# One transformer layer on one core: differences of the rotation on GpSimd, values projected in the opening, a later pause in the attention, and experts' results added to x by accumulating transfers

## The edit

- The subtraction of the rotation's two products moves from DVE to POOL for pairs 1 to 13, and stands between the scatters of the normalized rows (`turn_before`). Pair 0 and the late pairs stay on DVE.
- The values of tiles 0 to 23 are projected after the opening's transposes into the scores' banks and copied by ACT into a new tile `early`; the projection leaves the steps up to the pause. ACT spreads them after the softmax's exponential.
- The pause moves from step 22 to step 26, so that 14 pairs are rotated ahead of it and 2 among the experts.
- PE no longer waits for the gate's weights ahead of the first transposes.
- `token_results` is laid out so that one partition's tiles are neighbours. GpSimd adds kept outputs of tiles 0 to 21 to `acc` between the experts' scatters; after them 14 accumulating transfers, two per group of tiles, add the results straight onto `acc`. The second of a group waits for the first. One sum on GpSimd is left, for tiles 22 to 27.

```diff
@@ GpSimd: scatter of the rows
+            def turn(pair):
+                pool.wait_ge(prod_done, pair + 1)
+                pool.wait_ge(sines_done, pair + 1)
+                wait_from(pool, s_done, 2 * (pair - 1))
+                pool.tensor_tensor(rot_of(pair), rp[:, 0, :, :], rp[:, 1, :, :], ALU.subtract).then_inc(rot_done, 1)
+            turn(1)
...
                 for t in range(h * TILES // 2, (h + 1) * TILES // 2):
+                    for pair in range(2, LATE_PAIR):
+                        if turn_before(pair) == k * TILES + t:
+                            turn(pair)
                     pool.indirect_dma_start(xg_dram, bass.IndirectOffsetOnAxis(ap=pos[:, k, t:t + 1], axis=0),
                                             xn[:, t, :], None).then_inc(scattered[h], 16)
...
@@ GpSimd: results
-            for a, g in enumerate(ADD_ORDER):
-                ts = slice(GROUPS[g], GROUPS[g + 1])
-                pool.wait_ge(got_in[g], 32)
-                pool.tensor_tensor(got[1][:, ts, :], got[0][:, ts, :], got[1][:, ts, :], ALU.add).then_inc(part_done, 1)
...
-                pool.tensor_tensor(acc[:, ts, :], acc[:, ts, :], got[1][:, ts, :], ALU.add).then_inc(tile_done, 1)
+                if m % 3 == 2 and m // 3 < ADDED_EARLY:
+                    t = m // 3
+                    pool.wait_ge(o_kept, t + 1)
+                    pool.tensor_tensor(acc[:, t:t + 1, :], acc[:, t:t + 1, :], kept(slice(t, t + 1)), ALU.add).then_inc(added_early, 1)
...
+            y_t = y_dram.rearrange("(k p t) c -> k p t c", k=TOP_K, p=P)
+            for k in range(TOP_K):
+                for g in ADD_ORDER:
+                    ts = slice(GROUPS[g], GROUPS[g + 1])
+                    wait_from(pool, got_in[g], 16 * k)
+                    pool.dma_start(acc[:, ts, :], y_t[k][:, ts, :], accum_op=ALU.add).then_inc(got_in[g], 16)
+            ts = slice(ADDED_EARLY, KEPT)
+            pool.wait_ge(o_kept, KEPT)
+            pool.wait_ge(got_in[FIRST_ADDED - 1], 16 * TOP_K)
+            pool.tensor_tensor(acc[:, ts, :], acc[:, ts, :], kept(ts), ALU.add).then_inc(kept_added, 1)
@@ PE
             pe.wait_ge(consts_in, 16)
-            pe.wait_ge(gate_in, 32)
...
+                if g == 1:
+                    pe.wait_ge(gate_in, 32)
...
+            def early_values(batches):
+                for b in batches:
+                    wait_from(pe, early_ready, b - NG + 1)
+                    for u in range(4):
+                        t = 4 * b + u
+                        mm = pe.matmul(s_ps[:, b % NG, u * P:(u + 1) * P], xnT[:, t * P:(t + 1) * P], wv[:, :],
+                                       start=True, stop=True)
+                    mm.then_inc(early_done, 1)
+            early_values(range(NG))
@@ ACT
+            def keep_early(batches):
+                for b in batches:
+                    act.wait_ge(early_done, b + 1)
+                    act.copy(early[:, 4 * b:4 * (b + 1), :], s_ps[:, b % NG, :].rearrange("p (u c) -> p u c", u=4)
+                             ).then_inc(early_ready, 1)
@@ DVE
-                if 0 < pair < LATE_PAIR:
-                    ins = dve.tensor_tensor(rot_of(pair), rp[:, 0, :, :], rp[:, 1, :, :], ALU.subtract)
@@ sizes
-EXPERTS_BEHIND = 22
+EXPERTS_BEHIND = 26
+EARLY = 24
+def turn_before(pair):
+    return 2 if pair == 2 else 8 + 28 * (pair - 3) // 5
-GROUPS = (0, 8, 16, 24, 28, 30, 31, TILES)
+GROUPS = (0, 4, 12, 22, 28, 30, 31, TILES)
 FIRST_ADDED = 4
+ADDED_EARLY = GROUPS[FIRST_ADDED - 1]
 KEPT = GROUPS[FIRST_ADDED]
 ADD_ORDER = (0, 1, 4, 5, 6, 2, 3)
```

More of the change, by code:

```diff
@@ L87, in constants @@
     for c in range(TOP_K):
-        k[:, K_TOKEN + c * TILES:K_TOKEN + (c + 1) * TILES] = c * TOKENS + np.arange(TILES)[None, :] * P + row[:, None]
+        k[:, K_TOKEN + c * TILES:K_TOKEN + (c + 1) * TILES] = c * TOKENS + np.arange(TILES)[None, :] + row[:, None] * TILES
     return k
@@ L112, in build @@
         wp = sb("wp", [P, P])
+        early = sb("early_values", [P, EARLY, C])
         raw = sb("raw_weights", [P, 5, P])
@@ L174, in build @@
         ys = sb("ys", [P, RING, P])
-        got = [xn[:, :, 0:C], wall[:, :, :].rearrange("p e w -> p (e w)")[:, 0:TILES * C].rearrange("p (t c) -> p t c", c=C)]
         v_ps = ctx.enter_context(nc.psum_tensor("v_ps", [P, 4, P], F32))
@@ L205, in build @@
         wqks_ready, sqk_done = sem("wqks_ready"), sem("sqk_done")
+        early_done, early_ready = sem("early_done"), sem("early_ready")
         qk_done, sines_done, prod_done, sw_done, rot_done, km_ready = (
@@ L209, in build @@
             sem("v_done"), sem("vbd_ready"), sem("s_done"), sem("max_done"), sem("sub_done"))
+        added_early = sem("added_early")
         rsum_done, o_kept, kept_added = sem("rsum_done"), sem("o_kept"), sem("kept_added")
@@ L220, in build @@
         got_in = [sem(f"got_in{g}") for g in range(len(GROUPS) - 1)]
-        part_done, tile_done, out_done = sem("part_done"), sem("tile_done"), sem("out_done")
+        out_done = sem("out_done")
         lg_ps = y_ps[:, :, :].rearrange("p a c -> p (a c)")
@@ L315, in _ @@
                 load_slots(q)
[L318 to L321, removed]
-                ts = slice(GROUPS[g], GROUPS[g + 1])
-                for k in range(TOP_K):
-                    sp.dma_start(got[k][:, ts, :], y_t[k][:, ts, :]).then_inc(got_in[g], 16)
             for g in range(len(GROUPS) - 1):
                 ts = slice(GROUPS[g], GROUPS[g + 1])
-                if g < FIRST_ADDED:
-                    sp.wait_ge(tile_done, ADD_ORDER.index(g) + 1)
+                if g < FIRST_ADDED - 1:
+                    sp.wait_ge(got_in[g], 16 * TOP_K)
+                elif g == FIRST_ADDED - 1:
+                    sp.wait_ge(kept_added, 1)
                 else:
@@ L389, in _ @@
                 scatter(1, h)
+            for pair in range(2, LATE_PAIR):
+                if turn_before(pair) >= TOP_K * TILES:
+                    turn(pair)
             for m in range(SLOT_TILES):
@@ L397, in _ @@
                                         oob_is_err=False).then_inc(res_out[w], 16)
-            for a, g in enumerate(ADD_ORDER):
-                ts = slice(GROUPS[g], GROUPS[g + 1])
-                pool.wait_ge(got_in[g], 32)
-                pool.tensor_tensor(got[1][:, ts, :], got[0][:, ts, :], got[1][:, ts, :], ALU.add).then_inc(part_done, 1)
[L404 to L409, removed]
-                pool.tensor_tensor(acc[:, ts, :], acc[:, ts, :], got[1][:, ts, :], ALU.add).then_inc(tile_done, 1)
+                if m % 3 == 2 and m // 3 < ADDED_EARLY:
+                    t = m // 3
+                    pool.wait_ge(o_kept, t + 1)
+                    pool.tensor_tensor(acc[:, t:t + 1, :], acc[:, t:t + 1, :], kept(slice(t, t + 1)), ALU.add).then_inc(added_early, 1)
+            pool.wait_ge(added_early, ADDED_EARLY)
+            pool.wait_ge(added_early, ADDED_EARLY)
+            for r in range(RING):
+                pool.wait_ge(res_out[r], 16 * ((SLOT_TILES - 1 - r) // RING + 1))
+            y_t = y_dram.rearrange("(k p t) c -> k p t c", k=TOP_K, p=P)
[8 more added lines that the diff above has]
+            pool.tensor_tensor(acc[:, ts, :], acc[:, ts, :], kept(ts), ALU.add).then_inc(kept_added, 1)
         @block.tensor
@@ L419, in project @@
                 if pair < LATE_PAIR:
-                    wait_from(pe, vbd_ready, 2 * pair - 4)
                     wait_from(pe, sines_done, pair)
@@ L431, in project_swapped @@
             def project_swapped(pair):
-                wait_from(pe, vbd_ready, 2 * pair - 3)
                 pe.wait_ge(prod_done, pair + 1)
@@ L470, in _ @@
                     project(0)
+            def early_values(batches):
[7 more added lines that the diff above has]
+            early_values(range(NG))
             def route_counts(k):
                 if k == -1:
+                    early_values(range(NG, EARLY // 4))
                     pe.wait_ge(route, ROUTE_BOTH)
@@ L484, in project_values @@
             def project_values(n):
[L486 to L490, removed]
+                pe.wait_ge(vbd_ready, n - 2)
+                pe.wait_ge(prod_done, LATE_PAIR)
+                pe.wait_ge(sines_done, LATE_PAIR)
                 if n == EXPERTS_BEHIND + 1:
@@ L495, in project_values, with project_output @@
                 pe.matmul(v_ps[:, 0, :], xnT[:, (n - 2) * P:(n - 1) * P], wv[:, :], start=True, stop=True).then_inc(v_done, 1)
+            def project_output(n):
+                pe.wait_ge(yT_ready, n - 3)
+                if n == EXPERTS_BEHIND + 1:
+                    pe.wait_ge(biased, SLOT_TILES - 1)
+                pe.matmul(y_ps[:, 2, :], yT[:, n % 2, :], wp[:, :], start=True, stop=True).then_inc(o_done, 1)
             def scores(m):
@@ L517, in attention @@
                             pe.wait_ge(prod_done, TILES // 2)
+                        if n == 1:
+                            pe.wait_ge(early_ready, EARLY // 4)
                         scores(n - 1).then_inc(s_done, 1)
                 if part == 1:
```

(44 more changed lines are left out.)

## What the kernel has to compute

```python
x  = L0_attn_x                                  # (2, 2048, 128)
xn = layernorm(x)
# attention: 16 heads of 8 channels, in chunks of 64 tokens, rotary positions
q, k, v = split(xn @ w_attn.T)
q, k = apply_rope(q, cos, sin), apply_rope(k, cos, sin)
p = softmax(q @ k.T / sqrt(8))                  # inside each chunk of 64 tokens
attn = (p @ v) @ w_proj.T
# experts: 8, top 2 of each token, softmax of the two gate values as weights
h   = gelu(xn @ W1[e] + b1[e])                  # 128 -> 512
ffn = sum over the token's 2 experts of weight * (h @ W2[e] + b2[e])
out = x + attn + ffn
```

## The kernel as it stood

| | |
|---|---|
| time, median of 3 runs | 332.8 us (332.55 to 337.44) |
| profiled execution, its own time / its span | 334.76 us / 333.0 us |
| busy: PE, DVE, ACT, POOL | 291.8 (88%), 266.9 (80%), 209.1 (63%), 184.7 (55%) us |
| opening, up to the first scores' softmax | 0 to 41.5 us |
| attention up to the pause | to about 145 us |
| experts (first and last matmul of the hidden layer's line L601 or L610) | 145.3 to 283.1 us |
| rest of the attention, sums and stores | to 333.0 us |
| loads of `token_results` begin | 288.0 us |
| GB/s of slices 36 and 37 of 40 (291 to 308 us), with those loads | 239 and 264 |

### Profiler output for the unedited kernel

The page is one execution under the profiler, slowest core; times in us unless marked ns, Lnnn a source line. Parts: engine busy times, 40 slices in busy tenths (PEclk is TensorE's granted clock), DMA queues, the critical chain, the costliest instruction groups (busy, mean ns, idle before and its releaser), DMA issues.

```text
span 333.0 us, 10419 instructions
## 1 busy us (share of the span) xinstructions
PE 291.8 (88%) x3852; PEld 252.0 (76%) x3852; DVE 266.9 (80%) x535; ACT 209.1 (63%) x648; POOL 184.7 (55%) x177
## 2 busy tenths in 40 slices
PE   0694759999999999789999999999999999888883
PEld 0673446767766667579999999999999999766662
DVE  4869799999999999987767769659666663999683
ACT  3761134665555666666776767767777778777460
POOL 1530006777777777105665655766656665349990
PEclk9999657999999999999999999999999999999798
DMA  7999994111111111501222222222222201299222
GB/s 208 273 190 180 225 314 123 57 59 51 58 51 50 51 51 59 141 6 42 71 62 65 65 70 67 76 60 64 74 56 72 72 27 40 66 239 264 72 67 63
DMA packets 47537, 32.48 MB, mean 98 GB/s; under 512 B 3786, under 2 KB 44269, under 8 KB 47488
## 3 DMA queue, kind: packets, MB, share of 16 engines
q1 hardware_dynamic: 43168, 23.36, 30.6%
q0 software_dynamic: 4320, 8.47, 7.8%
HBM read 16.47 MB, written 15.80 MB: 97 GB/s over the span
## 4 chain that ended last, share of the span: by engine, by line
PE 48%; DVE 7%; issue 3%; ACT 0%; DVEq 0%
PE t_ps L601 19%; PE y_ps L610 19%; DVE sb_rsum L993 3%; DVE sb_mx L972 3%; PE v_ps L593 2%; PE t_ps L530 2%; PE y_ps L561 1%; PE s_ps L505 1%; DVE sb_probs L985 1%; PE s_ps L428 1%; PE y_ps L567 1%; PE y_ps L538 1%; ACT sb_xnT L681 0%; DVE sb_yT L998 0%; PE v_ps L610 0%
## 5 line engine op out<-in xcount | busy, mean ns | idle before, releaser
L395 POOL DMA_INDIRECT token_results<-sb_ys,sb_xs x71 | 84.7, 1193 | 67.5 <-ACT sb_ys L716 56.3
L709 ACT ACTIVATE sb_hT<-t_ps,sb_wl 128x128 f32<-128x128 f32 x284 | 81.0, 368 | 37.6 <-PE t_ps L601 36.3
L374 POOL DMA_INDIRECT slot_rows<-sb_xn,sb_pos x64 | 62.4, 974 | 50.6 <-DVE sb_late L918 30.5
L601 PE MATMUL t_ps<-sb_xsT,sb_wl 128*128 128x128 f32 x568 | 75.2, 276 | 0.0
L610 PE MATMUL y_ps<-sb_wl,sb_hT 128*128 128x128 f32 x560 | 74.0, 275 | 0.0
L1007 DVE COPY sb_wl<-sb_expert_weights 128x1156 f32 x71 | 54.9, 773 | 20.8 <-issue 20.7
L601 PEld LDWEIGHTS t_ps<-sb_xsT,sb_wl 128*128 128x128 f32 x568 | 69.0, 192 | 0.4
L610 PEld LDWEIGHTS y_ps<-sb_wl,sb_hT 128*128 128x128 f32 x560 | 68.2, 192 | 0.0
L985 DVE TENSOR_TENSOR sb_probs<-s_ps,sb_mx 128x1024 f32<-128x1024 f32 x32 | 39.2, 1224 | 1.1
L530 PEld LDWEIGHTS t_ps<-sb_consts,sb_probs 128*128 128x128 f32 x256 | 29.6, 148 | 12.5 <-issue 12.3
L972 DVE TENSOR_REDUCE sb_mx<-s_ps 128x16 f32<-128x1024 f32 x32 | 38.8, 1214 | 0.0
(11 more groups left out here) (120 smaller groups left out, 380.1 us busy)
## 6 DMA issues: line engine op xcount, KB each, us to landing
slot_rows<-sb_zeros SPq DMA_DIRECT2D x1, 4680.0 KB, 30.1
sb_xs<-slot_rows SPq DMA_DIRECT2D x36, 130.0 KB, 2.3
sb_expert_weights<-in_L_ffn_w SPq DMA_DIRECT2D x1, 2048.0 KB, 34.0
sb_expert_weights<-in_L_ffn_w SPq DMA_DIRECT2D x8, 256.0 KB, 6.4
sb_xn<-token_results SPq DMA_DIRECT2D x3, 512.0 KB, 5.4
sb_expert_weights<-token_results SPq DMA_DIRECT2D x3, 512.0 KB, 7.6
out<-sb_acc SPq DMA_DIRECT2D x3, 512.0 KB, 4.2
sb_acc<-in_L_attn_x SPq DMA_DIRECT2D x3, 384.0 KB, 5.6
```

What stands on the lines that cost most here:

```text
L374: pool.indirect_dma_start(xg_dram, bass.IndirectOffsetOnAxis(ap=pos[:, k, t:t + 1], axis=0), xn[:, t, :], None).then_inc(scattered[h], 16)
L395: pool.indirect_dma_start(y_dram, bass.IndirectOffsetOnAxis(ap=xs[:, u, ICOL:ROW].bitcast(I32), axis=0), ys[:, w, :], None, bounds_check=T ...
L601: mm = pe.matmul(t_ps[:, FC * (m % 2) + f, :], wl[:, m % RING, f * P:(f + 1) * P], xsT[:, m % 2, :], start=True, stop=True)
L709: ins = act.activation(hT[:, m % 2, f, :], t_ps[:, FC * (m % 2) + f, :], ACT.Gelu, bias=wl[:, m % RING, W_B1 + f:W_B1 + f + 1])
```

## Measured

The kernel now needs 0.65% more time.

| | before | after |
|---|---|---|
| time, median of 20 runs | 334.02 us | 335.66 us |
| ratio after to before, 95% interval | | 1.0065 [1.0047, 1.0083] |
| span of the profiled execution | 333.0 us | 334.5 us |
| softmax maximum of step 22 / of step 26 (last ahead of the pause) | 139.41 / - | - / 148.38 us |
| first softmax maximum behind the experts | 283.30 us (step 23) | 292.05 us (step 27) |

The kernel is slower by 0.65%, where 7 to 8 us less were forecast. The gain was there until late: at step 32 the changed kernel is 8.9 us ahead. From there to the end it takes 23.9 us, where the kernel before took 13.5 us.

A forecast was written before the change was run, and what follows sets the result against it. DVE was taken to bound the attention on both sides of the pause, PE the experts. A cost of 9 to 11 us ahead, against gains behind, among the experts and in the opening, gave 325.5 us, range 319 to 332.

The forecast's parts named there:

- Steps ahead of the pause: Attention before the experts: DVE's step falls from 4.57 to about 4.22 us; 26 steps instead of 22 cost 9 to 11 us.
- Experts: Among the experts, where PE is the bound: two pairs fewer projected, four matmuls a pair at 0.4 us, 1.6 us less.
- Opening: Start of the kernel: earlier first transposes and a warmer PE give about 1 us.
- Four steps fewer behind the experts: Attention after the experts: four steps of 3.64 us go, 14.6 us, and perhaps 1 us more of disturbed steps.
- The sum of these: Whole kernel: the costs and gains of steps, experts and opening together give 7 to 8 us less.
- they hide behind the nine steps left: Behind the last expert: accumulating transfers move 4.2 MB at 250 GB/s in 17 us, hidden by the remaining steps.
- its way to a time that is not faster: Kernel's end: transfers at half rate take 34 us from about 294 us, last sum and stores follow, end about 335 us.

## Looking back

### Why the prediction was wrong

The main cause: the results of the experts reach x too late. Their 14 accumulating transfers move 4.2 MB in 26.8 us (297.3 to 324.1 us), and on GpSimd a sum of 1.8 us and 8.4 us of its drain follow, to the end of the span at 334.5 us. With the same transfers plain instead of accumulating, and nothing else changed (x and the kept outputs are then missing from the result), the kernel took 325.3 us, 10.4 us less.

- **Steps ahead of the pause: right.** Taking the subtraction from DVE was to shorten a step (one tile through the pipeline of the attention) from 4.57 to 4.22 us, with GpSimd close behind. A pair takes 8.35 us, 4.18 a step; GpSimd's subtraction took 1.29 us and kept up. The last softmax ahead of the pause moved by 9.0 us (139.41 to 148.38 us), where 9 to 11 us were counted.
- **Experts: wrong by 1.4 us.** Two pairs fewer projected among them were to give 1.6 us, from four matmuls a pair at 0.4 us. That is the price of one pair; for two it makes 3.2 us. PE's busy time on them fell from 4.1 to 2.1 us. From the last softmax ahead of the experts to the first behind them it is 143.67 us against 143.89 us, 0.2 us less. The prediction did not ask when the experts can begin: with the subtractions between them, GpSimd's last scatter ends at 147.0 instead of 134.6 us, and PE waits 1.3 us for the first slots. Up to the experts' first hidden matmul (at 143.04 us before, not at the 145.3 us of the table of times) 0.8 us are lost; from there on 1.1 us are gained.
- **Opening: wrong by about 0.8 us.** 1 us was counted for the earlier transposes and a warmer PE, and the first softmax came at 41.36 instead of 41.54 us. The clock did show it: with the values projected there, the granted clock from 30 to 40 us was 1.00 instead of 0.66 of 2.4 GHz, and DVE waited 0.70 instead of 1.65 us for PE's counts of the routing. But DVE's routing began 0.4 us later (28.18 against 27.79 us), and one of its instructions, on 128x8 elements, took 1.13 instead of 0.17 us beside GpSimd's first subtraction (40.15 to 41.41 us). It is as long in the run with plain transfers and short where only the results' path was changed and the rotation stayed on DVE; why is not shown.
- **Four steps fewer behind the experts: the right way, and 2 us too small.** A step there takes 3.65 us as before. 15.6 us were counted, 1 us of it for disturbed steps; from the first softmax behind the experts to that of step 32 it is 18.55 instead of 36.17 us, 17.6 us less, as five steps before took 21.3 us and not 18.3.
- **The sum of these: met at step 32, in part by luck.** The terms make 7 to 9 us, where 7 to 8 were forecast, and at step 32 the kernel was 8.9 us ahead. The steps behind the experts gave 2 us more than counted, the experts and the opening 2.2 us less. So the 325.3 us with plain transfers, next to the forecast of 325.5 us, do not prove each term.
- **The step that failed: "they hide behind the nine steps left".** It priced 4.2 MB at the 250 GB/s of plain loads, 17 us. Plain, they do take 16.0 us; accumulating, 26.8 us, at 157 GB/s, and then they do not hide: DVE stands 5.9 us for tile 28. The prediction had half the rate as its way to a time that is not faster, at 335 us, and gave it too little weight, though no row before held an accumulating transfer. That the time came out beside this 335 us is luck in part: the rate was 157 and not 125 GB/s, and behind the last sum came GpSimd's drain and not the stores. The Trainium skill, "DMA: Bandwidth & Descriptors", section "Anatomy of one DMA — SWDGE (gpsimd) path", has a fit of 2.0 us plus bytes over 436 GB/s for a transfer; an estimate by that page for 4.2 MB in one is 11.6 us. Both measured figures, for 14 transfers, are above it, and the measurement decides.
- **A term that was missing: how GpSimd's program ends.** Its drain is in every trace, and before it was over 1.1 us ahead of SP's end and cost nothing. After, it begins with a sum that waits for the last transfer. With only that sum moved to DVE the kernel took 331.9 us, 0.5% faster than before. Beyond it, with DVE's wait for tile 28 taken out as well, 331.4 us, no difference that the intervals tell.

The second transfer of a group waits for the first. The Trainium skill, "DMA: Bandwidth & Descriptors", section "Rules for kernel authors", states that an accumulating transfer beside another access of the same bytes can lose a write and that the earlier one's semaphore has to be waited for. The trace has that wait, 2.65 us on GpSimd ahead of the second round; it is not what cost the time, as the plain transfers had the same wait (1.50 us) and took 10.8 us less.

The late pause is the other half of the cause, as the traces read; no run moved the pause alone, nor the rotation or the early values. With the pause behind step 26 and the results loaded and summed in the old way, the kernel took 339.7 us: nine steps, 31 us of work when no tile waits, are shorter than either way of bringing the results home. Work that was moved away from behind the experts had been a cover.

### What to carry to other kernels

When work is moved out of the last stretch, ask what it was hiding, and sum the other chain there from its release to the end: transfers, the sum behind them, the stores and each engine's drain. A kind of transfer that the profile of before does not contain has no price there; measure it alone before a sum depends on it hiding. Keep the last instruction of GpSimd well ahead of the end, or give its last piece of work to another engine.

### What the runs showed of the hardware

- An accumulating byte kept the DMA engines busy about twice as long as a plain one: 0.887 x 16 x 26.8 us = 380 us of engine time for 4.2 MB, against 0.755 x 16 x 16.0 us = 193 us plain. The accumulating transfers went in more and smaller packets (2016 against 1120), but at the same size too a packet took longer: one of 4096 bytes 328 ns, the median of 256 in the trace, against 159 ns, the median of 512 plain ones.
- To issue an accumulating transfer took GpSimd 0.85 us, a plain one 0.54 us.
- GpSimd's drain at the end of the program lasts long: 8.4 us behind its last sum in the changed kernel, 7.2 us with no direct transfers on its queue (the old sums with the late pause: 329.70 + 8.49 us, less a sum that ended at 331.00 us). Where the last sum was moved to DVE it ended 13.9 and 14.2 us behind the last issue, with accumulating transfers still under way, and some 4.6 us behind their last packet. What it waits for was not tried.
- Accumulating transfers on the kernel before (with the early sums and the layout that belong to them), hidden behind 13 steps, made it slower by 1.35% [1.08, 1.61]: the steps beside them lost 3.3 us against the kernel before, with two stops of PE of 2.27 and 2.10 us where that has one of 1.56 us. Why PE stopped there and not in the changed kernel is open.
